# Key stage and attention of a transformer layer in one block, with the first attention tile loaded and spread inside the key stage

## What was changed

The key stage's functions are no longer a block: each engine runs its key stage, its attention and its routing one after the other in the last block, with no barrier between. Attention's buffers for loads (`qst`, `vrep`), the first of the two spread buffers (`qbd0`, `vbd0`) and the small ones are kept apart from the key stage's; `qbd1`, `vbd1`, `pr` and `prT` share their place with it and have waits instead. The first tile is loaded after group 4 of the key stage and spread by GpSimd in it, the second is loaded right after the last store. The high and low part of the queries lie in one buffer and go to memory in one store a group. The first tile's weighting of a tile before it (which isn't there) is left out, and so is the clearing of `vbd1` and `prT1` for it. On TensorE and VectorE the first 6 tiles are written out ahead of the loop. The load of the exponential's table moves to the front of the key stage.

```diff
-def rounds(eng, total, span, step):
+def rounds(eng, total, span, step, head=0):
     whole = total // span * span
-    with eng.Fori(0, total // span) as i:
+    for j in range(head * span):
+        step(j // 2, j % 2, j)
+    with eng.Fori(head, total // span) as i:
...
         with ExitStack() as two:
...
+            def load_tile(e, i, u):
+                tok = i * (2 * P) + u * P
+                for k in range(4):
+                    e.dma_start(qst[u][QB * k:QB * (k + 1), :, :],
+                                q_scr[k // 2, :, :, bass.ds(tok, P)].rearrange("g r t -> r g t")).then_inc(d_q[u], 16)
+                for r in range(4):
+                    src = v_scr[bass.ds(tok, KW), :].rearrange("(n k) d -> k n d", k=QB)
+                    e.dma_start(vrep[u][QB * r:QB * r + QB, :, :], src).then_inc(d_v[u], 16)
...
-            def _(e):
+            def qkv_scalar(e):
...
+                e.activation(tload[:, :], ident[0:1, 0:1], ACT.Exp)
                 modulated(0)
...
-            def _(e):
+            def qkv_sync(e):
...
-                    e.wait_ge(a_q, j + 1)
-                    e.dma_start(q_scr[0, :, :, tok:tok + GRP].rearrange("g r t -> (g r) t"), qhi[j % 2][:, :].bitcast(F32)).then_inc(d_qs[j % 2], 16)
                     e.wait_ge(a_v, j + 1)
                     e.dma_start(v_scr[...
                     e.wait_ge(v_qlo, j + 1)
-                    e.dma_start(q_scr[1, :, :, tok:tok + GRP].rearrange("g r t -> (g r) t"), qlo[j % 2][:, :].bitcast(F32)).then_inc(d_qs[j % 2], 16)
+                    e.dma_start(q_scr[:, :, :, tok:tok + GRP].rearrange("k g r t -> (g r) k t"), qhl[j % 2][:, :, :].bitcast(F32)).then_inc(d_qs[j % 2], 16)
+                    if j == 4:
+                        e.wait_ge(p_mod, MODS)
+                        e.wait_ge(d_qs[0], 16)
+                        e.wait_ge(d_vs[0], 16)
+                        load_tile(e, 0, 0)
+                load_tile(e, 0, 1)
                 for u in range(2):
                     e.wait_ge(d_vs[u], 16 * (NG // 2))
-                    e.wait_ge(d_qs[u], 32 * (NG // 2))
+                    e.wait_ge(d_qs[u], 16 * (NG // 2))
                     e.wait_ge(d_ks[u], KFL * (NG // 4))
...
             def weighted(e, i, u, blocks):
                 w = 1 - u
+                if is_first(i, u):
+                    if KBLK - 1 in blocks:
+                        e.sem_inc(t_o.sem, 1)
+                    return
...
             def attend_gpsimd(e):
-                e.memset(vbd[1][:, :, :], 0.0).then_inc(s_zp, 1)
-                e.memset(prT[1][:, :, :], 0.0).then_inc(s_zp, 1)
...
+                queries(0, 0)
+                values(0, 0)
+                e.wait_ge(t_stk, HP * NG)
+                e.wait_ge(d_ks[0], KFL * (NG // 4))
+                for lo, n in ((0, EDGE), (WIN - EDGE, EDGE)):
+                    e.memset(strided(pr[:, 0, 0:1], lo, [[WIN, 4 * (HG - 1)], [1, n]]), 0.0).then_inc(s_zp, 1)
+                e.memset(pr[:, HG - 1, :], 0.0).then_inc(s_zp, 1)
+                for u in range(2):
+                    e.wait_ge(d_vs[u], 16 * (NG // 2))
+                    e.wait_ge(d_qs[u], 16 * (NG // 2))
                 queries(0, 1)
-                values(0, 0)
+                e.wait_ge(d_ks[1], KFL * (NG // 4))
                 tiles(e, NT, 2, 2, step)
...
             def attend_tensor(e):
-                e.wait_ge(s_z, 8)
-                e.wait_ge(s_zp, 2)
+                for have in (a_hT, a_stk, a_v, v_stk, v_klo, v_qlo):
+                    e.wait_ge(have, NG)
+                e.wait_ge(p_mod, MODS)
+                e.wait_ge(d_ks[0], KFL * (NG // 4))
+                e.wait_ge(d_ks[1], KFL)
+                e.wait_ge(s_z, 4)
+                e.wait_ge(s_zp, 3)
...
             def attend_vector(e):
...
-                e.wait_ge(s_z, 7)
-                e.wait_ge(s_zp, 2)
-
-                e.wait_ge(d_q[0], 64)
-                spread_queries(e, 0).then_inc(s_z, 1)
+                e.wait_ge(s_z, 4)
+                e.wait_ge(s_zp, 3)
+                e.wait_ge(d_qs[0], 16 * (NG // 2))
...
             @block.sync
             def _(e):
+                qkv_sync(e)
                 attend_sync(e)
                 route_sync(e)
```

More of the change, by code:

```diff
@@ L191, in build @@
         masks = sb("masks", [P, TPB, 4 * WIN], BF16, attn)
[L196 to L205, removed]
+        qst = [sb(f"qst{u}", [P, HG, P], F32, attn) for u in range(2)]
@@ new lines, in build @@
+        vrep2 = sb("vrep2", [P, 2, KBLK, D], F32, attn)
+        vrep = [vrep2[:, u, :, :] for u in range(2)]
+        qbd = [sb("qbd0", [P, HG, 4, 4 * QB], F32R, attn), None]
+        vbd = [sb("vbd0", [P, KBLK, D], F32, attn), None]
+        nmax = sb("nmax", [P, 4 * HG], F32, attn)
+        rs = [sb(f"rs{u}", [P, 32], F32, attn) for u in range(2)]
+        rsT = sb("rsT", [P, 32], F32, attn)
+        rden = sb("rden", [P, 32], F32, attn)
+        rbc = sb("rbc", [P, P], F32, attn)
+        oT = sb("oT", [P, P], F32, attn)
@@ new lines, in build @@
+        xg = sb("xg", [P, D], F32, attn)
+        tload = sb("tload", [1, 1], F32, attn)
+        xa = sb("xa", [P, D], F32, attn)
+        modrow = strided(vrep2[:, :, :, :], 0, [[4 * D, B], [1, 4 * D]])
+        hn, sgn = hn2[0:2], hn2[2]
+        qkv = ExitStack()
+        qhl, vn = [None] * 2, [None] * 2
+        qhl[1] = sb("qhl1", [P, 2, GRP], F32R, qkv)
+        vn[1] = sb("vn1", [P, 4, D], F32, qkv)
+        wqs = sb("wqs", [P, D], F32, qkv)
+        wk_sb = sb("wk_sb", [P, D], F32, qkv)
@@ new lines, in build @@
+        wv_sb = sb("wv_sb", [P, D], F32, qkv)
+        pick = sb("pick", [P, 2, HP, 4, QB], F32R, qkv)
+        hT = [sb(f"hT{u}", [P, GRP], F32, qkv) for u in range(2)]
+        khi, klo = [None] * 2, [None] * 2
+        khi[0] = sb("khi0", [P, 2, GRP], F32R, qkv)
+        klo[0] = sb("klo0", [P, 2, GRP], F32R, qkv)
+        qhl[0] = sb("qhl0", [P, 2, GRP], F32R, qkv)
+        vn[0] = sb("vn0", [P, 4, D], F32, qkv)
+        khi[1] = sb("khi1", [P, 2, GRP], F32R, qkv)
+        klo[1] = sb("klo1", [P, 2, GRP], F32R, qkv)
@@ L206, in build @@
+        pickf = sb("pickf", [P, 2, HP, 4, QB], F32, qkv)
+        cvr = sb("cvr", [P, D], F32, qkv)
+        bfc_bc = sb("bfc_bc", [P, D], F32, qkv)
+        mint = sb("mint", [P, WIN], BF16, qkv)
         with ExitStack() as one:
@@ L470, in _ @@
                     e.wait_ge(t1, 5 + b)
-                    e.activation(modrow[:, b, :], ps_row[b][:, :], ACT.Copy).then_inc(a1, 1)
+                    e.activation(strided(modrow, b * 4 * D, [[1, 4 * D]]), ps_row[b][:, :], ACT.Copy).then_inc(a1, 1)
                 e.wait_ge(v1, nv["var"])
@@ L505, in build @@
         with ExitStack() as two:
[L506 to L513, removed]
+            pTr = pb(two, "pTr", [P, GRP])
+            pSt = [[None] * HP for u in range(2)]
+            pSt[0][0] = pb(two, "pSt00", [P, GRP])
+            pSt[0][1] = pb(two, "pSt01", [P, GRP])
             pK = pb(two, "pK", [P, GRP])
+            pV = pb(two, "pV", [P, GRP])
+            pSt[1][0] = pb(two, "pSt10", [P, GRP])
+            pSt[1][1] = pb(two, "pSt11", [P, GRP])
             pQ = pb(two, "pQ", [P, GRP])
-            pV = pb(two, "pV", [P, GRP])
-            pSt = [[pb(two, f"pSt{u}{k}", [P, GRP]) for k in range(HP)] for u in range(2)]
             v_hn, v_klo, v_qlo, v_stk = sem("v_hn"), sem("v_klo"), sem("v_qlo"), sem("v_stk")
@@ L521, in build @@
             p_mod, v_cst = sem("p_mod"), sem("v_cst")
-            sgn = sb("sgn", [P, B, D], F32, two)
             d_ks = [sem(f"d_ks{u}") for u in range(2)]
@@ L526, in build @@
             KFL = 16 * 4 * HP
-            block = two.enter_context(nc.Block())
+            MODS = 19
+            d_q = [sem(f"d_q{u}") for u in range(2)]
+            d_v = [sem(f"d_v{u}") for u in range(2)]
+            def load_tile(e, i, u):
[6 more added lines that the diff above has]
+                    e.dma_start(vrep[u][QB * r:QB * r + QB, :, :], src).then_inc(d_v[u], 16)
             def stacked(j, k):
@@ L536, in sent, with qkv_vector @@
                     e.wait_ge(d_ks[j // 2 % 2], KFL * (j // 4))
-            @block.vector
-            def _(e):
+            def qkv_vector(e):
                 def normalised(j, rows):
@@ L556, in step @@
                     if j >= 2:
-                        e.wait_ge(d_qs[j % 2], 32 * (j // 2))
+                        e.wait_ge(d_qs[j % 2], 16 * (j // 2))
                     e.wait_ge(a_q, j + 1)
-                    e.scalar_tensor_tensor(out=qlo[j % 2][:, :], in0=pQ[:, :], scalar=bqs[:, 0:1],
-                                           in1=qhi[j % 2][:, :].bitcast(F32), op0=ALU.add, op1=ALU.subtract).then_inc(v_qlo, 1)
+                    e.scalar_tensor_tensor(out=qhl[j % 2][:, 1, :], in0=pQ[:, :], scalar=bqs[:, 0:1],
+                                           in1=qhl[j % 2][:, 0, :].bitcast(F32), op0=ALU.add, op1=ALU.subtract).then_inc(v_qlo, 1)
                     if j + 2 < NG:
@@ L577, in _ @@
                     step(j)
```

(75 more changed lines are left out.)

## The computation

```python
def attention(x, alpha, Wq, bq, Wk, bk, Wv, bv, W_o, Wfc, bfc):   # x: 4 x 1024 x 128, 16 heads of 8
    half = w // 2                       # w between 24 and 120, computed from the last two rows of x
    q, k, v = heads(x @ Wq + bq), heads(x @ Wk + bk), heads(x @ Wv + bv)
    scores = einsum('bhqd,bhkd->bhqk', q, k) / sqrt(8)
    scores = where(abs(i - j) <= half, scores, -1e30)          # a band round the diagonal
    out = einsum('bhqk,bhkd->bhqd', softmax(scores), v)
    out = einsum('bhqd,hdk->bhqk', out, W_o)
    return join_heads(out) @ Wfc + bfc

mod = silu(c) @ wmod                    # sa, ca, ga, sb, cb, gb
h = layernorm(x) * (1 + ca) + sa
x = x + ga * attention(h, ...)
h = layernorm(x) * (1 + cb) + sb
x = x + gb * mixture_of_8_experts_top_2(h, ...)                # router, gates, two matrices each
```

## Where the time went without the edit

| | |
|---|---|
| measured time | 561.45 us (561.42 to 562.97) |
| profiled execution | 561.55 us, its span 559.8 us |
| TensorE matmul busy | 476.6 us, 85% |
| VectorE (DVE) busy | 414.0 us, 74% |
| ScalarE (ACT) busy | 392.9 us, 70% |
| GpSimd (POOL) busy | 369.1 us, 66% |
| queries of a tile (`qst`), issue to landing, median | 2.2 us |
| values of a tile (`vrep`), issue to landing, median | 2.9 us |

### One profiled run, no edit

The page is one execution under the profiler, slowest core; times in us unless marked ns, Lnnn a source line. Parts: engine busy times, 40 slices in busy tenths (PEclk is TensorE's granted clock), DMA queues, the critical chain, the costliest instruction groups (busy, mean ns, idle before and its releaser), DMA issues.

```text
span 559.8 us, 18344 instructions
## 1 busy us (share of the span) xinstructions
PE 476.6 (85%) x5050; PEld 389.3 (70%) x5051; DVE 414.0 (74%) x1088; ACT 392.9 (70%) x1599; POOL 369.1 (66%) x316
## 2 busy tenths in 40 slices
PE   2599509999999999999999899955899999999947
PEld 1266307777777777777777644425899999999937
DVE  7898428998999999999999877863655555568804
ACT  3366517998998998998999888733556566599730
POOL 1193028888888888888886317777777777545440
PEclk9989958999999999999999699986999999999987
DMA  8249964444444444444441097124334333622326
GB/s 200 47 117 259 279 174 113 116 114 112 112 112 112 112 112 112 112 112 112 113 112 40 6 297 147 55 83 109 90 110 105 93 91 94 204 66 71 111 69 195
DMA packets 106049, 67.26 MB, mean 120 GB/s; under 512 B 17194, under 2 KB 98354, under 8 KB 106002
## 3 DMA queue, kind: packets, MB, share of 16 engines
q1 hardware_dynamic: 101458, 57.34, 40.4%
q0 software_dynamic: 4544, 9.38, 4.8%
HBM read 42.40 MB, written 19.82 MB: 111 GB/s over the span
## 4 chain that ended last, share of the span: by engine, by line
PE 46%; ACT 17%; DVE 10%; issue 6%; DMA 3%; POOL 2%; SPq 1%; DVEq 1%; ACTq 0%; POOLq 0%
ACT pr L923 16%; PE pAm L1712 11%; PE pS L948 6%; PE pSpm L1720 6%; PE pScm L1720 5%; PE pO L807 5%; PE pS L952 3%; PE pRF L818 3%; DVE nmax L991 3%; PE pAm L1637 3%; DVE prT L832 2%; POOL xs L1272 2%; DMA hg<-xs 1%; PE pSpm L1644 1%; PE pXm L1704 1%
## 5 line engine op out<-in xcount | busy, mean ns | idle before, releaser
L923 ACT ACTIVATE pr<-pS,nmax 128x152 f32<-128x152 f32 x512 | 191.7, 394 | 25.6 <-DVE nmax L991 25.3
L1385 ACT ACTIVATE act<-pAm,w1t 128x128 f32<-128x128 f32 x312 | 89.4, 376 | 58.7 <-PE pAm L1712 58.3
L948 PE MATMUL pS<-kst,qbd 128*128 (+1 forms) x512 | 114.2, 334 | 18.6 <-DVE qbd L774 17.3
L774 POOL TENSOR_TENSOR qbd<-qst,eqd 128x2048 fp32r<-128x2048 f32 x31 | 111.6, 3601 | 5.0 <-DMA qst<-q_scr 4.7
L923 ACT ACTIVATION_READ_ACCUMULATOR pr<-pS,nmax 128x1 f32 x512 | 109.1, 213 | 0.0
L1282 POOL DMA_INDIRECT y_scr<-ys,si x78 | 76.4, 980 | 44.5 <-PE pAm L1712 25.8
L991 DVE TENSOR_REDUCE nmax<-pS 128x4 f32<-128x608 f32 x128 | 97.0, 758 | 11.4 <-ACT pr L923 6.9
L948 PEld LDWEIGHTS pS<-kst,qbd 128*128 128x128 f32 x512 | 82.4, 194 | 30.3 <-issue 19.7
L998 DVE STREAM_TRANSPOSE prT<-pr 128x640 f32<-128x640 f32 x96 | 81.1, 845 | 8.8 <-ACT pr L923 2.3
L1712 PE MATMUL pAm<-hgT,w1t 128*128 128x128 f32 x624 | 83.6, 278 | 1.7 <-DVE w1t L1526 1.7
L952 PE MATMUL pS<-masks,identb 128*128 (+1 forms) x256 | 80.0, 313 | 0.0
(11 more groups left out here) (280 smaller groups left out, 755.1 us busy)
## 6 DMA issues: line engine op xcount, KB each, us to landing
vrep<-v_scr SPq DMA_DIRECT2D x128, 128.0 KB, 2.9
qst<-q_scr SPq DMA_DIRECT2D x128, 64.0 KB, 2.2
hg<-xs SPq DMA_DIRECT2D x78, 65.0 KB
h_all<-y_scr SPq DMA_DIRECT2D x16, 256.0 KB, 5.0
x_all<-in_L_attn_x SPq DMA_DIRECT2D x4, 512.0 KB, 6.3
q_scr<-qhi SPq DMA_DIRECT2D x8, 256.0 KB, 3.5
v_scr<-vn SPq DMA_DIRECT2D x8, 256.0 KB, 3.7
q_scr<-qlo SPq DMA_DIRECT2D x8, 256.0 KB, 3.8
```

The lines of the kernel that those rows point to most:

```text
L774: return e.tensor_tensor(qbd[u][:, :, :, :].rearrange("p g q (h t) -> p (g q) h t", h=4), strided(qst[u][:, :, :], 0, [[QB, 4 * HG], [0, 4 ...
L923: e.activation(pr[:, hg, q * WIN + EDGE:q * WIN + EDGE + SPAN], scored(j, hg)[:, lo:lo + SPAN], ACT.Exp, bias=nmax[:, k:k + 1], scale=-1.0 ...
L948: e.matmul(scored(j, hg)[:, q * KW:(q + 1) * KW], qbd[u][:, hg, q, :], kst[:, hg, bass.ds(tok, KW)], start=q % 2 == 0, stop=False, skip_gr ...
L1385: e.activation(ac(u)[:, k, :], pU[u % W][:, k, :], ACT.Relu, bias=w1t[u // 2 % 4][:, u % 2, FF + D + k:FF + D + k + 1]).then_inc(a_up.sem, 1)
```

## Forecast, written ahead of the run

Between the stages a chain through memory was taken to bound the kernel; the second tile's exponentials 6.4 us earlier, plus a little for clock and first-tile work, make 7 us: 554.5 us, range 550.5 to 558.5.

## On the chip

Run time went up by 17.2%.

The changed kernel takes 656.82 us (654.3 to 660.38, 10 runs) against 560.29 us for the kernel before, run beside it: ratio 1.1717, interval 1.1686 to 1.1749, 96.5 us slower. Its profiled execution took 651.6 us, with a span of 650.0 us against 559.8.

A forecast was written before the change was run, and what follows sets the result against it.

The forecast's parts named there:

- an earlier second tile: Hand-over from key stage to attention: second tile's exponentials begin near 87 instead of 93.40 us, 6.4 us earlier.
- the same steady tiles: Attention after the second tile's start: both programs run alike, so the end moves by as much as that start, 6.4 us.
- the border between the stages: Key stage to attention: 14.6 us almost without TensorE work, a chain through memory from which the first tile is taken out.
- stores held back and longer code: Key stage: added loads delay stores, second tile no earlier, longer code and table load add some; 565 us; slower given 0.05.
- the last store is issued near 75.5 us: End of the key stage: last store issued near 75.5 us with the delay, against 72.41 before.
- the lead of the second tile: Start of attention: second tile's exponentials 6.4 us earlier, near 87 against 93.40 us, carried to the end.
- the 2.5 us forecast: Key stage: delay of 2.5 us from the first tile's added load and issues, partly given back by merged query stores.
- it was forecast 5.0 us: Second tile's load: last store issued near 75.5, loads issued by 77.5 and landed near 80.5 us, then the spread.
- a hotter clock and less work in the first tile: Small extra gain in attention, bringing the 6.4 us to 7.
- near 70: First tile in attention: its scores need only key copies and short clears, so could start near 70 us, against 83.16 before.

## Afterwards

### Why the prediction was wrong

**What was forecast.** A gain of about 7 us, 554.5 us, from an earlier second tile; what came is 656.82 us against 560.29, a loss of 96.5 us.

**The main cause of the outcome is a wait that moved in SyncE's loop.** The change makes SyncE wait for the value buffer to be free before it issues a tile's query loads; before, it issued them first and waited only then. The value buffer comes free when GpSimd has spread the values, and the next thing GpSimd has to do is to spread the very queries that this load brings. So the load's issue and flight, which before lay beside GpSimd's work, lie in a ring with it, a chain of steps in which each tile's last step releases the next tile's first. In the changed kernel round 210 us it measures: value spread 1.89 us, then 3.72 us until the queries are there (0.22 to the first issue, 1.77 of issues, 1.73 from there to the start of the spread), query spread 3.60 us, and 1.05 us for the two residual additions and the gaps between them. That is 10.26 us, and the next value spread starts 10.26 us after the last (209.30 to 219.56).

From the second tile to the last the query spreads follow each other every 10.38 us, against 7.02 before; 30 intervals at 3.36 us are 101 us. Taken off are 3.4 us for GpSimd's earlier second tile (81.36 against 84.76), so that the last query spread starts 97.3 us later (392.78 against 295.50), and some 5 us behind it: from there to the router's first matmul it is 18.3 us, against 23.2 before. That matmul comes 92 us later (411.04 against 318.7), and the profiled spans differ by 90.2 us. The measured medians differ by 96.5 us; the profiled execution, at 651.6 us, was below all ten timed ones of its kernel (654.3 to 660.38).

**That it is this wait, and nothing else in the change, the runs show from both sides.** The changed kernel with the query loads put back ahead of that wait took 555.77 us, with everything else of the change in it. The kernel before with only that wait moved took 662.31 us, against 560.61 without. With two of the four query loads ahead of the wait and two behind it, the changed kernel took 621.86 us. It is the query load and not the value load that comes late: in the changed kernel GpSimd has 0.0 us of idle time ahead of its value spreads and 143.3 us ahead of its query spreads, 135.4 of them put down to query loads.

**The step of the prediction that failed** is its sentence that from the second tile on both programs run the same steady tiles, by which an earlier second tile moves the end by as much. The runs showed a tile of 10.38 us in place of 7.02. The prediction works out the border between the stages, which the change is about, and does not mention the shared load function, in which the order of two waits and eight DMA issues was new. The rows needed were in the trace of the kernel before. GpSimd is busy 35.2 to 36.1 us in each stretch of 40 us from 120 to 280 us. One of them, as busy time of PE, PEld, DVE, ACT and POOL (instructions), granted clock, DMA share and GB/s:

```profile
200.00:240.00 40.00, 37.29 (x575) 30.19 (x576) 36.91 (x64) 37.08 (x196) 35.24 (x25) 1.00 0.42 106
```

Of a 7.0 us tile GpSimd's work is 3.60 + 0.46 + 0.46 + 1.89 = 6.4 us, and a query load takes 1.77 us to issue its four parts and 2.2 us for one to land. An engine with 0.6 us of slack a tile can't have 3.7 us of a load between two of its own instructions. Nor was this among the prediction's ways to a slower time: it named stores held back and longer code, for 565 us.

**The part about the border was right in its mechanism, and its gain was forecast too large.** It was forecast that the last store is issued near 75.5 us, the second tile's queries are spread by 84.1 and its exponentials begin near 87; the trace has 75.90, 84.96 and 87.76. In the changed kernel with the query loads put back ahead of the value buffer's wait they begin at 88.72, 4.7 us before the 93.40 of the kernel before, and that kernel is 4.8 us faster (555.77 us against 560.61). So there the lead of the second tile does reach the end, as was forecast, and a time near the forecast 554.5 was to be had.

The lead was put at 6.4 us and measured 4.7 there. Two terms were too small. The last store, put near 75.5 us, is issued at 76.09, for the key stage is held up by more than the 2.5 us forecast: its last key copy starts at 72.33 against 67.85 before, 4.5 us later (3.4 in the changed kernel, where ScalarE waits 6.73 us for a query store to land, and waited 2.53 before). And from the last store's issue to the start of the second tile's spread it was forecast 5.0 us and took 6.2 (76.09 to 82.32), of which the four query issues alone are 3.11 us, against 1.78 in the kernel before. The further 0.6 us for a hotter clock and less work in the first tile does not show: 4.7 us at the second tile, 4.8 at the end. That the first scores start at 72.70 and not near 70 has no price of its own, since the second tile waits for its load and spread.

**TensorE's clock is a result and not the cause.** Busy time, granted clock, DMA share and GB/s from 200 to 240 us in the changed kernel:

```profile
200.00:240.00 40.00, 31.25 (x388) 25.17 (x387) 26.46 (x44) 25.91 (x135) 23.82 (x15) 0.79 0.30 79
```

Two pairs of score matmuls in it, one before a wait for a query spread and one behind it:

```profile
213.48 0.50 PE L976 MATMUL pS<-kst,qbd 128*128 x2
...
218.75 0.79 PE L976 MATMUL pS<-kst,qbd 128*128 x2 [3.11 <-POOL qbd L800]
```

Before, the clock there was 1.00, and 575 matmul records stood where there are now 388. In the changed kernel TensorE waits up to 4.1 us for a query spread, 22 times between 95 and 400 us, and its granted clock over attention's stretches of 40 us has a mean of 0.79 to 0.87, so part of the time it stood at the lower of its two levels, 1.2 GHz instead of 2.4. The Trainium skill, "TensorE: Matmul & The Clock Gate", section "HAM oscillation — how this bites in real kernels", describes a matmul loop that waits for a DMA at every tile and starts each next one at the slow clock; this trace agrees, though TensorE waits here for the spread behind the DMA: the pair of matmuls takes 0.50 us before the wait and 0.79 behind it, and the stretch's clock is 0.79. But the ring runs over GpSimd, SyncE and the DMA and not over TensorE (of GpSimd's 29 waits ahead of a query spread between 95 and 400 us, 27 are put down to the query load and 2 to TensorE), and with the query loads put back ahead of the wait the clock from 120 us to 280 us is 1.00 by itself.

**A repeated gap that a lack of buffers does not explain.** The Trainium skill, "Perfetto Trace Analysis", section "Optimization Strategy", says that one and the same gap on the engine that should be busy can mean that there is too little room for the next tile. Here GpSimd, the engine that was busy 35 of 40 us before, waited for the query load 27 times between 95 and 400 us, 109.5 us in all, and both kernels had two query buffers and two value buffers. The measurement decides for another cause: with the buffers untouched and one wait put back the waits went down to 2, of 0.8 us in all. First the changed kernel, then the one with the wait put back:

```profile
POOL qbd L800 <- DMA qst<-q_scr: 109.5, 27, 5.4
...
POOL qbd L801 <- DMA qst<-q_scr: 0.8, 2, 0.6
```

Whether a third value buffer would have hidden the moved wait, no run shows.

### What to carry to other kernels

Where one queue issues loads for several buffers, the order of its waits is part of the schedule: a load that can go out must not stand behind a wait for another buffer, above all not one that the load's own consumer releases. When a diff folds two loads into a helper, write down for each load which waits stand ahead of it before and after, even where the change is about something else. And before calling the steady part unchanged, compare an engine's slack per tile there (0.6 us of GpSimd's here) with the latency that such a wait would put between two of its instructions (3.7 us here).
